# TensorE sums a decoder layer's residual rows, its turned y and the last two h times c in PSUM; the first tile state is split in two

### What does this kernel compute?

```python
# x (32, 64, 256), ctx_512 (32, 64, 64), float32
x = x + ssm(_layernorm(x))             # d_state 16
x = x + cross_attention(_layernorm(x), ctx_512)
x = x + moe_ffn(_layernorm(x))         # 8 routed experts, 2 of them per row, and one shared

def ssm(xn):                           # the end of it
    # h[b, t, d, s]: a scan over t for each of the 16 states s
    y = jnp.einsum('bts,btds->btd', C_ssm, h) + D_param * xc
    return y
```

### What was edited?

At the tail TensorE forms the sum itself: rows of x by a matmul with the identity, and y and the last two products h times c each by matmuls against the identity, which turn them, all accumulated in the two PSUM banks of the tail. GpSimd's two last additions (and in the prologue VectorE's two) and VectorE's additions of x are gone. The layernorm's statistics and ScalarE's normalization read PSUM, and ScalarE copies the sum out to x1. The tail is in two parts: tail_early takes one bank with all but the last product, tail_late the rest. Apart from that, the state of FFN tile 0 is opened (v, and the product of the state before with c) ahead of the x2 sums, and closed (floors and scan) where it stood; TensorE's broadcasts for it are sent earlier.

```diff
 SLOTS = 3
 
 
-def y_n(g):
-
-    return NS if g else NS - 2
-
-
 def y_base(g):
 
-    return sum(y_n(i) for i in range(g))
+    return g * (NS - 2)
 
 
 DOWN_LAG = 4
...
         x3_ps = [bank[5], bank[6]]
         w2_ps = [bank[2], bank[6]]
         tail_ps = [bank[0], bank[1]]
+
+        def tail_rows(t):
+            return tail_ps[t // 2][:, (t % 2) * D:(t % 2 + 1) * D]
+
         w13_ps = [bank[6], bank[7]]
         conv_ps = [bank[7], bank[2]]
 
...
 
             def load_x(g):
                 if g >= 2:
-                    sp.wait_ge(*s.at("tail", (g - 1) * TAIL_N))
+                    sp.wait_ge(*s.at("pe_yt", g - 1))
                 load(f"ld_x_{g % 2}", x_raws[g % 2][:, :, :], a["x"][bass.ds(g * GT, GT), :].rearrange("(n p) d -> p n d", p=P))
 
             def load_ctx(g):
...
                         rstd(1, g + 1)
                     for n in states(TILE0 + m, ahead and m > 0):
                         unit(g + 1, n)
-                    if ahead and m == TAIL_C:
-                        pool.wait_ge(*s.at("unit", (g + 2) * NS * UNIT_N))
-                        add_y(g + 1, NS - 2)
-                        add_y(g + 1, NS - 1)
                     ffn_tile(g, m)
                     if ahead and m == KEYS_AT[1]:
                         add_keys(g + 1)
...
                 n = g * LN_PARTS[k] + part_
                 act.wait_ge(*s.at(f"ln{k + 1}", (n + 1) * ln_out(k)))
                 for t in range(part_ * TT // LN_PARTS[k], (part_ + 1) * TT // LN_PARTS[k]):
-                    nc.scalar.activation(xn[:, t, :], x[:, t, :], ACT.Identity, bias=ln_s[k][:, 2, t:t + 1],
+                    src = tail_rows(t) if k == 1 else x[:, t, :]
+                    nc.scalar.activation(xn[:, t, :], src, ACT.Identity, bias=ln_s[k][:, 2, t:t + 1],
                                          scale=ln_s[k][:, 1, t:t + 1]).then_inc(s[f"act_xn{k + 1}"], 1)
 
             def front_conv_in(g, k):
...
                     nc.scalar.activation(both, both, ACT.Relu, bias=minus_floor[:, 0:1]).then_inc(s["act_above"], 1)
                     act.wait_ge(*s.at("act_above", done))
                     nc.scalar.activation(both, both, ACT.Copy, bias=LOG_FLOOR).then_inc(s["act_da"], KD)
+
+            def tail_x1(g):
+
+                act.wait_ge(*s.at("ln2", g * ln_out(1) + TT))
+                if g:
+                    act.wait_ge(*s.at("x2_ready", (g - 1) * 4 + 2))
+                else:
+                    act.wait_ge(*s.at("w13_hi", MT))
+                    act.wait_ge(*s.at("pe_w13", MT))
+                for j in range(2):
+                    evict(x1[:, 2 * j:2 * j + 2, :], tail_ps[j][:, :].rearrange("p (t d) -> p t d", t=2), "act_x1")
 
             def tail_hq(g):
                 act.wait_ge(*s.at("pe_x2t", g + 1))
...
                     w13_lo(m)
                 for p in pairs_at(n):
                     fold_pair(p)
+            tail_x1(0)
             fold_pair(FOLD_LAST[0])
             normed(1, 0, x1, xn2)
             fold_pair(FOLD_LAST[1])
...
                     for n in now:
                         decay(g + 1, n)
                     if ahead and m == TAIL_LN + 1:
+                        tail_x1(g + 1)
                         normed(1, g + 1, x1, xn2)
                 if further:
                     for n in states(PRE, True):
...
                 ts = slice(tiles[0], tiles[-1] + 1)
                 step = ln[k].start(n)
                 for t in tiles:
-                    step.mark(V.bn_stats(st[:, t, :], x[:, t, :]))
+                    step.mark(V.bn_stats(st[:, t, :], tail_rows(t) if k == 1 else x[:, t, :]))
 
                 dve.wait_ge(*step.at(len(tiles)))
                 step.mark(V.memset(w[:, 2, ts], 0.0))
...
                 V.tensor_tensor(h[:, n % SLOTS], h[:, n % SLOTS], c, ALU.mult).then_inc(s["hc"], 1)
 
             def unit(g, n):
+                unit_open(g, n)
+                unit_close(g, n)
+
+            def unit_open(g, n):
 
                 steps.start(g * NS + n)
                 if n == 0:
...
                 steps.mark(V.tensor_tensor(v[:, :, :], u[g % 2][:, :, :], b, ALU.mult))
                 if n:
                     times_c(g, n - 1)
+
+            def unit_close(g, n):
+
                 if not act_floors(g, n):
                     dve.wait_ge(*s.at("act_da", (g * NS + n + 1) * KD))
                     d3 = da[:, n % 2].rearrange("p k (b t) -> p (k b) t", b=NB)[:, :, 1:]
...
                                                 v[:, :, :].rearrange("p k t -> p (k t)"),
                                                 0.0, ALU.mult, ALU.add))
 
-            tail_s = Steps(dve, s, "tail", TAIL_N)
-
-            def tail_rest(g):
-                rest, last = h[:, (NS - 2) % SLOTS], h[:, (NS - 1) % SLOTS]
-                dve.wait_ge(*s.at("hc", (g + 1) * NS))
-                V.tensor_tensor(last, last, rest, ALU.add).then_inc(s["y_tail"], 1)
-                dve.wait_ge(*s.at("y_tail", 1))
-                dve.wait_ge(*s.at("y_add", y_base(g + 1)))
-                V.tensor_tensor(y[:, :, :], y[:, :, :], last, ALU.add).then_inc(s["y_tail"], 1)
-                dve.wait_ge(*s.at("y_tail", 2))
-
             def tail_ln(g):
 
-                tail_s.start(g)
                 dve.wait_ge(*s.at("pe_yt", g + 1))
-                if g == 0:
-                    dve.wait_ge(*s.at("w13_hi", MT))
-                    dve.wait_ge(*s.at("pe_w13", MT))
-                for j in range(2):
-                    tail_s.mark(V.tensor_tensor(x1[:, 2 * j:2 * j + 2, :], x_raws[g % 2][:, 2 * j:2 * j + 2, :],
-                                                tail_ps[j][:, :].rearrange("p (t d) -> p t d", t=2), ALU.add))
-                dve.wait_ge(*tail_s.at(TAIL_N))
                 layernorm(1, g, x1)
 
             def hq_lo(g):
...
             V.tensor_tensor(gate_lo[:, :, :], gate_w[:, :, :], gate_hi[:, :, :].bitcast(f32),
                             ALU.subtract).then_inc(s["gate_split"], 1)
             times_c(0, NS - 1)
-            tail_rest(0)
             front_series(1, 0)
             tail_ln(0)
             front_series(1, 1)
...
                     for n in states(PAIR0 + p, ahead):
                         unit(g + 1, n)
                 dve.wait_ge(*s.at("out_done", g * 16))
+                for n in states(TILE0, ahead):
+                    unit_open(g + 1, n)
+                dve.wait_ge(*s.at("act_x1", (g + 1) * 2))
                 for j in range(2):
                     if j:
                         if further:
...
                     if m:
                         ffn_tile(g, m)
                     for n in states(TILE0 + m, ahead):
-                        unit(g + 1, n)
+                        if m:
+                            unit_open(g + 1, n)
+                        unit_close(g + 1, n)
                     if ahead and m == TAIL_C:
                         times_c(g + 1, NS - 1)
                     if further and m == TAIL_C:
...
                     send_c(g, n - 1)
                 send_b(g, n)
 
-            def tail_yt(g):
-                if g:
-                    pe.wait_ge(*s.at("y_add", y_base(g + 1)))
-                else:
-                    pe.wait_ge(*s.at("y_tail", 2))
-                for t in range(TT):
-                    for k in range(KD):
-                        at_ = (t % 2) * D + k * P
-                        last = nc.tensor.transpose(tail_ps[t // 2][:, at_:at_ + P], y[:, k, t * P:(t + 1) * P],
-                                                   ident[:, :])
-                last.then_inc(s["pe_yt"], 1)
+            def tail_terms(j, terms, first):
+
+                def rows(t):
+                    if first:
+                        mm(tail_rows(t), ident[:, :], first[:, t, :], start=t % 2 == 0, stop=False, skip_group_check=True)
+
+                for t in (2 * j, 2 * j + 1):
+                    rows(t)
+                for src, end in terms:
+                    for t in (2 * j, 2 * j + 1):
+                        for k in range(KD):
+                            last = mm(tail_rows(t)[:, k * P:(k + 1) * P], src[:, k, t * P:(t + 1) * P], ident[:, :],
+                                      start=False, stop=end and t % 2 == 1 and k == KD - 1, skip_group_check=True)
+                return last
+
+            def tail_early(g):
+
+                pe.wait_ge(*s.at("unit", ((g + 1) * NS - 1) * UNIT_N + 1))
+                pe.wait_ge(*s.at("y_add", y_base(g + 1)))
+                pe.wait_ge(*s.at("hc", (g + 1) * NS - 1))
+                tail_terms(1, ((y, False), (h[:, (NS - 2) % SLOTS], False)), x_raws[g % 2])
+
+            def tail_late(g):
+
+                last_h = h[:, (NS - 1) % SLOTS]
+                pe.wait_ge(*s.at("hc", (g + 1) * NS))
+                tail_terms(1, ((last_h, True),), None)
+                tail_terms(0, ((y, False), (h[:, (NS - 2) % SLOTS], False), (last_h, True)),
+                           x_raws[g % 2]).then_inc(s["pe_yt"], 1)
 
             def tail_x2t(g):
```

(18 more changed lines are left out.)

### Where does the old version spend its time?

One profiled execution on the slowest core, in us unless ns is written; L12 is line 12 of the kernel. 1 busy time (PEld: TensorE's weight loads), 2 busy tenths in 40 slices (PEclk: granted clock), 3 DMA queues, 4 the chain that ended last, 5 costly groups with the idle time before them and its releaser, 6 DMA issues. The chain is left out here.

```text
span 1009.2 us, 12016 instructions
## 1 busy us (share of the span) xinstructions
PE 851.4 (84%) x4156; PEld 587.9 (58%) x4156; DVE 762.6 (76%) x1005; ACT 469.7 (47%) x1177; POOL 313.6 (31%) x195
## 2 busy tenths in 40 slices
PE   0368887699997779899987879999977798999898
PEld 0154356355575558465675657665755584667786
DVE  4699998988979997888979997799578844342532
ACT  3565684355645454356725524444354422443221
POOL 4023331123221672133313661233216720000132
PEclk9669975899998899999997999999988999999899
DMA  9035951111102323311103324211032233110341
GB/s 306 5 125 219 338 213 32 64 63 43 52 1 75 98 84 136 94 64 53 43 1 100 104 72 130 92 70 57 1 99 76 82 115 113 66 45 19 100 146 52
DMA packets 43996, 92.00 MB, mean 91 GB/s; under 512 B 8032, under 2 KB 19552, under 8 KB 43328
## 3 DMA queue, kind: packets, MB, share of 16 engines
q1 hardware_dynamic: 43936, 91.23, 26.7%
HBM read 76.02 MB, written 15.20 MB: 90 GB/s over the span
## 5 line engine op out<-in xcount | busy, mean ns | idle before, releaser
L1378 PE MATMUL bank<-x_hi,w_hl 128*128 128x512 f32 x752 | 268.8, 420 | 22.5 <-DVE region L1210 11.8
L552 POOL TENSOR_TENSOR y<-y,h 128x1024 f32<-128x1024 f32 x62 | 152.5, 2460 | 188.2 <-DVE h L1127 187.6
L1378 PEld LDWEIGHTS bank<-x_hi,w_hl 128*128 128x128 f32 x752 | 145.7, 194 | 63.8 <-issue 33.4
L1127 DVE TENSOR_TENSOR_SCAN h<-da,v 128x1024 f32<-128x1024 f32 x64 | 155.3, 2427 | 5.9
L1378 PE MATMUL bank<-x_lo,w_hl 128*128 128x512 f32 x376 | 150.9, 401 | 0.0
L617 ACT ACTIVATE region<-bank 128x512 f32<-128x512 f32 x116 | 69.1, 597 | 171.6 <-PE bank L1510 113.4
L565 POOL TENSOR_TENSOR region<-region 128x512 f32<-128x512 f32 x52 | 84.8, 1632 | 177.3 <-ACT region L617 143.2
L1183 DVE TENSOR_TENSOR region<-bank,rope_q 128x1024 f32<-128x1024 f32 x96 | 115.3, 1220 | 26.0 <-PE bank L1378 23.5
L1510 PE MATMUL bank<-region,n_mat 128*64 128x512 f32 x512 | 122.7, 623 | 11.7 <-ACT region L749 8.3
L749 ACT ACTIVATE region<-bank,sm_s 128x64 f32<-128x64 f32 x256 | 76.2, 323 | 58.7 <-DVE sm_s L1195 58.7
L1636 PE MATMUL bank<-w,region 128*128 128x256 f32 x416 | 100.9, 390 | 0.0
(11 more groups left out here) (185 smaller groups left out, 1258.1 us busy)
## 6 DMA issues: line engine op xcount, KB each, us to landing
w_hl<-w_split SPq DMA_DIRECT2D x52, 512.0 KB, 3.9
w_hl<-w_split SPq DMA_DIRECT2D x32, 768.0 KB, 4.3
w<-in_w SPq DMA_DIRECT2D x52, 128.0 KB, 2.2
w_split<-w_hl SPq DMA_DIRECT2D x8, 768.0 KB, 3.3
x<-in_w SPq DMA_DIRECT2D x13, 256.0 KB, 9.3
x_raw<-in_x SPq DMA_DIRECT2D x4, 512.0 KB, 5.0
region<-in_wq SPq DMA_DIRECT2D x1, 2048.0 KB, 9.6
w_split<-x_hi SPq DMA_DIRECT2D x4, 512.0 KB, 6.0
```

Source lines behind the costliest of these rows:

```text
L552: nc.gpsimd.tensor_tensor(y[:, :, :], y[:, :, :], h[:, n % SLOTS], ALU.add).then_inc(s["y_add"], 1)
L1127: steps.link(V.tensor_tensor_scan(h[:, n % SLOTS].rearrange("p k t -> p (k t)"), da[:, n % 2].rearrange("p k t -> p (k t)"), v[:, :, :].re ...
L1378: last = mm(b, l, r, start=i_ == 0, stop=i_ == len(pairs) - 1)
```

### What were the times without the change?

| what | before |
| --- | --- |
| time, median of 3 runs | 1012.19 us (1008.7 to 1012.51) |
| the profiled execution: its own time, its span | 1011.23 us, 1009.2 us |
| PE busy | 851.4 us (84%), 4156 matmuls |
| DVE busy | 762.6 us (76%) |
| ACT busy | 469.7 us (47%) |
| POOL busy | 313.6 us (31%) |
| mean granted TensorE clock | 0.923 |
| PE's wait at the turn of y (L1464) for GpSimd's sums (L552) | 12.0 us in 3 waits |
| PE's wait at the turn of y in the prologue, for VectorE's sum (L1140) | 4.1 us in 1 wait |
| VectorE's idle time before the x2 sums (L1333) | 16.0 us in 4 waits |

### What happened to the run time?

Change in run time: -0.37%.

The changed kernel takes 1009.12 us as the median of 20 runs (1007.55 to 1013.23), and the kernel before 1013.14 us beside it (1008.7 to 1018.03). The ratio is 0.9963, with a 95% interval of 0.9947 to 0.9978: 4 us saved, where the prediction's sum had some 12.5 us, and outside the range of 993 to 1008 us.

What follows compares the result with a forecast made beforehand. TensorE was taken to end the path at the tail, idle behind GpSimd's sums. Tails 8.4 us, split 5.4 us and prologue 0.5 us made 14 us, less about 1.5 us for the copy: 999.5 us, range 993 to 1008 us.

Steps and rivals of the forecast that it cites:

- the prediction's sum: Whole kernel: 14 us saved by tails, split state and prologue, less about 1.5 us for ScalarE's new copy of x1.
- the price of the matmuls that TensorE took over: At each tail: 24 products 128 wide and 4 of 256 take about 3.5 us, 1.3 us of it before the last product.
- The forecast for the three tails: Tails of groups 1 to 3: 1.6 us from an earlier sum plus 1.2 us from full clock each, 8.4 us in all.
- the half clock behind it: Behind TensorE's idle time at the tail: without idling the clock stays full, which gives another 1.2 us per tail.
- The fear about the way behind the sum: Between sum and second layernorm: ScalarE's new copy of x1 costs about 1.5 us of the gain.
- The split state: First FFN tile: 2.4 us of work moves into VectorE's idle time before the x2 sum; 5.4 us gained over three groups.
- the tail of the first group: Prologue's tail: at a granted clock of 0.50 the added matmuls eat nearly all the sums cost, leaving 0.5 us gained.
- The strongest way to the other side: Opened state delays x2 sums, copy delays normalized rows' turn, 3 us each per group; near 1018 us; slower given 0.05.

### Why was the prediction wrong?

**The failed step: the price of the matmuls that TensorE took over.** The prediction said that 24 products of 128 columns and 4 of 256 take about 3.5 us. They take 7.1 us at each tail (800.25 to 807.34 in the last one). The rates were read from rows that say x8, as if these were eight matmuls; they were four. A plain float32 matmul of this kernel goes through TensorE in two recorded passes, each as long as a whole transpose of the same tile: 0.11 us for 128 columns. For 256 columns a pass takes 0.22 us. The code and the row together would have told: the down product of one FFN tile is four matmuls in the loop, and its row has x8. In the kernel after, the 28 matmuls of a sum are 56 records. The Trainium skill (FP8 and Floating Point Precision, section TensorE Precision Notes) gives four passes through the array for true FP32. The trace agrees in time if not in records: twelve products of 128 columns take 2.68 us, and at the full 2.4 GHz that is 4.2 cycles a column.

**So the tail gave nothing, and that is the main cause of the small gain.** From the last scan to the turn of the keys, three groups took 77.7 us before and 77.8 us after. With the tail's part of the change alone the kernel took 1013.57 us against 1014.09 us, a ratio of 0.9991 (0.9972 to 1.001). With two of the four terms left out, so that TensorE spends the 3.5 us that the prediction had counted, the same stretch fell to 67.0 us, and the kernel took 993.57 us against 1014.09 us. The forecast for the three tails had been 8.4 us; at the true price 3.6 us more fall due at each, 10.7 us in all. That is more than the forecast, and yet the three tails together came out even, because the prediction had read the last one, whose wait was the shortest (3.46 us, where the other two had 4.3 us each). That tail lost 0.84 us (25.09 to 25.93), as 2.8 less 3.6 has it; the other two gained 0.60 and 0.16 us.

**What was right about the tail.** TensorE's wait of 12.0 us in three for GpSimd's sums is gone, and so is the half clock behind it: the granted clock between 800 and 812 us is 1.00, where the stretch behind the idle time had 0.66 before, and the eight down passes take 1.73 us in place of 2.76 us. The lost time was real; it was exchanged for work of the same length.

**The fear about the way behind the sum was not borne out at the three tails of the body.** About 1.5 us had been taken off for ScalarE's new copy to x1. TensorE's wait for the normalized rows is 0.9 us over the whole kernel, as its waits show (line, who it waited for: us, times, longest):

```profile
PE bank L1390 <- ACT h L620: 0.9, 1, 0.9
```

That one wait is in the prologue, at 174.18 us. At the last tail the two copies take 1.09 us, and ScalarE is through with the normalized rows at 815.97, 0.65 us before TensorE comes to them at 816.62.

**The split state came out nearly as forecast.** The prediction had 5.4 us over three groups, as the opened state fills VectorE's idle time before the x2 sums. That idle time fell from 16.0 to 9.9 us over the four groups, and the stretch from the routing to the last scan became shorter by 1.4, 1.1 and 1.8 us, 4.3 us in all. With the split alone the kernel took 1009.09 us against 1014.09 us, a ratio of 0.9935 (0.9912 to 0.9959), so all of the measured gain can come from it. Two things were given back. TensorE's earlier broadcasts stand ahead of its output projection, and the first x2 sum starts 0.3 us later in each group (for the second one, 5.1 us behind the scan ahead of it where it was 4.8 us). And in the first FFN tiles VectorE and GpSimd now get in each other's way. VectorE in the kernel after, GpSimd in the same stretch, and then, in the kernel before, GpSimd's product in both tiles and the floor of the second (L1119):

```profile
743.91 0.69 DVE L1134 TENSOR_SCALAR v<-v 128x1024 f32<-128x1024 f32 x1
744.68 2.29 DVE L1142 TENSOR_TENSOR_SCAN h<-da,v 128x1024 f32<-128x1024 f32 x1
...
750.60 1.63 DVE L1134 TENSOR_SCALAR v<-v 128x1024 f32<-128x1024 f32 x1
```

```profile
745.22 2.84 POOL L563 TENSOR_TENSOR region<-region 128x512 f32<-128x512 f32 x1 [15.12 <-ACT region L611]
748.02 2.43 POOL L550 TENSOR_TENSOR y<-y,h 128x1024 f32<-128x1024 f32 x1
750.41 1.27 POOL L563 TENSOR_TENSOR region<-region 128x512 f32<-128x512 f32 x1
```

```profile
745.61 1.27 POOL L565 TENSOR_TENSOR region<-region 128x512 f32<-128x512 f32 x1 [15.57 <-ACT region L617]
...
752.26 1.29 POOL L565 TENSOR_TENSOR region<-region 128x512 f32<-128x512 f32 x1
...
753.44 0.68 DVE L1119 TENSOR_SCALAR v<-v 128x1024 f32<-128x1024 f32 x1
```

The floor of v (the instruction that clamps it from below) takes 0.69 us when GpSimd is idle. In the second tile GpSimd's product has begun 0.19 us earlier, and the floor takes 1.63 us: it ends at 752.23, 0.55 us behind the product's end. The product itself is not slowed by it: 1.27 us, where it was 1.29. Before, the floor of the second tile began when that product was nearly through, and took 0.68 us. GpSimd is slowed in the first tile, where its product takes 2.84 us while VectorE's scan runs (744.68 to 746.97); before, with no scan beside it, the product of the first tile took 1.27 us. The longer floor takes back 0.95 of the 2.45 us that the first scan had gained against the routing (4.64 us behind comb before, 2.19 us after). The Trainium skill (SBUF — State Buffer, section Who interferes with whom) says that a VectorE tensor_scalar in a two-port mode and a GpSimd instruction lock each other out for a whole instruction; the floor's end, 0.55 us behind the product's, agrees.

**The prologue.** The prediction gave 0.5 us to the tail of the first group. It lost instead: from the last scan to the keys 17.60 us before and 18.16 us after. The price of the matmuls is the main reason: the sum takes 8.3 us there (159.67 to 167.93), and with two terms left out the stretch took 14.88 us. Here the way behind the sum counts as well: ScalarE makes its two copies from 169.49, and TensorE then waits 0.5 and 0.9 us for ScalarE, where it had no such waits before. Against that, the clock did not stay at 0.50 as the prediction had it: it was 0.87 between 159 and 170 us.

**The sum, term by term.** The three tails gave nothing for 8.4 us, the prologue lost 0.6 us for a gain of 0.5, the split gave 4.3 us for 5.4, and the 1.5 us for the copy did not fall due in the body. That makes about 3.6 us, where the medians differ by 4.0.

**The strongest way to the other side**, an end near 1018 us by delayed x2 sums and a delayed turn, did not come: the x2 sums start 0.3 us later in each group, and TensorE waits for the normalized rows only in the prologue, 0.9 us.

### What carries over to other kernels?

Before a row of a profile gives the price of one instruction, divide its count by the number of instructions in the code: float32 matmuls count twice here, transposes once, and a turn by a plain float32 product costs twice a transpose. Taking an idle wait away pays only by the difference between the wait and the work that fills it; a kernel with some of that work left out shows at once what the work costs on the path. When two parts are changed at once, run each alone: one of them may hold the whole gain.

### What did the runs show that was not expected?

An instruction was slowed by one that shares no data with it: VectorE's floor of 128x1024 took 1.63 us beside a GpSimd product where it had taken 0.68, after the split had moved it by 2.8 us. And with TensorE's work fully in charge of the tail, its length no longer varied: 25.93 us in all three groups, with the split and without it, where it had been 25.09 to 26.53 us with the GpSimd sums.
